# Weights and x laid out transposed by the host, and 12 instead of 9 attention chunks ahead of the expert loop

### What is the reference?

```python
xn = layernorm(x)
# attention branch: linear attention, causal, no softmax
xa = layernorm(xn) * ln_g + ln_b
q, k, v = split(xa @ w_qkv + b_qkv)
k = k * sigmoid(xa @ w_gate + b_gate)
q, k = elu(q) + 1, elu(k) + 1
num = (mask * (q @ k.T)) @ v
den = sum(q * cumsum(k), -1) + 1e-6
attn = num / den @ w_proj + b_proj
# expert branch: top 2 of 8, weights renormalised
s = softmax(xn @ gate_w.T);  w, idx = top_k(s, 2);  w = w / sum(w)
ffn = sum over the 2 experts e of  w_e * ((silu(xn @ w1[e].T) * (xn @ w3[e].T)) @ w2[e].T)
out = x + attn + ffn
```

### Which lines change?

The host lays out x and all of w1, w3, w2 and the v part of w_qkv transposed, and the six bias and gain vectors as one array. The kernel reads these and drops the transposes of them with their copies; only k is still transposed on TensorE. The gate weights are read first, and each group of x is read twice, transposed and plain. The order of VectorE's work at the head changes, and EARLY goes from 9 to 12.

```diff
-    EARLY = 9
+    EARLY = 12
@@ sync
+            sp.dma_start(gw_raw[:, :], gate_w).then_inc(gw_in, 16)
             for g in range(NG):
+                sp.dma_start(xT[:, g * GW:(g + 1) * GW], xT_in[:, g * GW:(g + 1) * GW]).then_inc(xT_in_sem[g], 16)
                 sp.dma_start(acc[:, 4 * g:4 * g + 4, :], x_t[:, 4 * g:4 * g + 4, :]).then_inc(x_in[g], 16)
-                if g == 1:
-                    sp.dma_start(gw_raw[:, :], gate_w).then_inc(gw_in, 16)
-            for dst, src in ((wqkv, w_qkv), (wgate, w_gate), (wproj, w_proj)):
+            sp.dma_start(cols[:, :], vectors).then_inc(params_in, 16)
+            for dst, src in ((wqkv, w_qkv), (wgate, w_gate), (wproj, w_proj), (wvT, wvT_in)):
                 sp.dma_start(dst[:, :], src).then_inc(params_in, 16)
             sp.wait_ge(pad_set, 1)
             sp.dma_start(sorted_rows[:, :].rearrange("(p j) c -> p j c", p=P), pad_rows).then_inc(pad_stored, 16)
-            vectors = [b_qkv[0:D], b_qkv[D:2 * D], b_gate, ln_g, ln_b, b_qkv[2 * D:3 * D]]
-            for i, vec in enumerate(vectors):
-                sp.dma_start(cols[:, i:i + 1], vec.rearrange("(p o) -> p o", o=1)).then_inc(params_in, 16)
...
-            sp.dma_start(w1_raw[:, :, :], w1.rearrange("e h d -> (e h) d").rearrange("(n p) d -> p n d", p=P)).then_inc(w1_in, 16)
-            sp.dma_start(w3_raw[:, :, :], w3.rearrange("e h d -> (e h) d").rearrange("(n p) d -> p n d", p=P)).then_inc(w3_in, 16)
-            sp.dma_start(w2_raw[:, :, :], w2.rearrange("e d h -> d e h")).then_inc(w2_in, 16)
+            sp.dma_start(w13T[:, :, :], w13T_in.rearrange("d (w c) -> d w c", w=2)).then_inc(w13_in, 16)
+            sp.dma_start(w2T[:, :, :], w2T_in.rearrange("(c p) n -> p c n", p=P)).then_inc(w2_in, 16)
@@ scalar
-            turned_x(0)
-            turned_x(1)
-            std_of(0)
-            turned_x(2)
             act.wait_ge(gwT_ready, 1)
             nc.scalar.copy(gwT[:, :], bank[7][:, 0:E]).then_inc(gwT_set, 1)
-            turned_x(3)
+            std_of(0)
             std_of(1)
@@ vector
+            for step in range(3):
+                centred(step)
             stats_of(0)
-            stats_of(1, between=centred)
+            best_of(0)
+            stats_of(1)
+            rstd_of(0)
+            best_of(1)
+            rstd_of(1)
             stats_of(2)
-            rstd_of(0)
+            best_of(2)
             stats_of(3)
-            rstd_of(1)
-            best_of(0)
-            best_of(1)
-            best_of(2)
             best_of(3)
...
-            for n in range(W3_ACT, NFLAT):
-                dve.wait_ge(w3_ready, n - W3_ACT + 1)
-                ts, dst, rows = weight_tiles(NFLAT + n)
-                nc.vector.tensor_copy(dst, bank[6 + n % 2][0:rows, 0:len(ts) * P]).then_inc(w3_set, 1)
...
+            dve.wait_ge(w13_in, 16)
             attend(0, EARLY)
@@ tensor
-            for g in range(NG):
-                if g == NG - 1:
-                    pe.wait_ge(gw_c_set, 1)
-                    nc.tensor.transpose(bank[7][:, 0:E], gw_c[:, :], ident[0:E, 0:E]).then_inc(gwT_ready, 1)
-                turn_x(g)
+            pe.wait_ge(gw_c_set, 1)
+            nc.tensor.transpose(bank[7][:, 0:E], gw_c[:, :], ident[0:E, 0:E]).then_inc(gwT_ready, 1)
+            pe.wait_ge(gwT_set, 1)
             for g in range(NG):
                 logits_of(g)
...
-            for n in range(W3_ACT, NFLAT):
-                pe.wait_ge(weights_in(NFLAT + n), 16)
-                if n >= W3_ACT + 2:
-                    pe.wait_ge(w3_set, n - W3_ACT - 1)
-                transpose_to(bank[6 + n % 2], *weight_tiles(NFLAT + n)[0::2]).then_inc(w3_ready, 1)
-
-                if NG + n - W3_ACT < BESIDE:
-                    turn(NG + n - W3_ACT)
```

More of the change, by code:

```diff
@@ L22, with build @@
 RING = 6
-def build(nc, x, w_qkv, b_qkv, w_gate, b_gate, w_proj, b_proj, ln_g, ln_b, gate_w, w1, w3, w2, out):
+def build(nc, x, xT_in, w_qkv, wvT_in, w_gate, w_proj, vectors, b_proj, gate_w, w13T_in, w2T_in, out):
     _, T, D = x.shape
-    E, HID, _ = w1.shape
+    E = gate_w.shape[0]
+    HID = w13T_in.shape[1] // (2 * E)
     assert D == P and T % (4 * P) == 0
@@ L50, in build @@
     NHC = len(HC)
-    WT = E * HID // P
     HP = NHC * P
-    assert E == 8 and E * HID % P == 0 and NS % RING == LOAD and NT * E == P
+    assert E == 8 and NS % RING == LOAD and NT * E == P
     STEPS = NS // RING
@@ L99, in build @@
         bp_row = sb("bp_row", [P, D])
-        w1_raw = sb("w1_raw", [P, WT, D])
-        w3_raw = sb("w3_raw", [P, WT, D])
-        w2_raw = sb("w2_raw", [P, E, HID])
+        y_back_rows = sb("y_back_rows", [P, NT * TOP_K, D])
         w13T = sb("w13T", [P, 2, E * HID])
@@ L129, in build @@
         kT = late[:, T:2 * T]
-        y_in = [raw[:, h * BACK * TOP_K:(h + 1) * BACK * TOP_K, :].rearrange("p (t k) d -> p t k d", k=TOP_K)
-                for raw in (w1_raw, w3_raw) for h in range(NT // BACK // 2)]
+        y_in = [y_back_rows[:, h * BACK * TOP_K:(h + 1) * BACK * TOP_K, :].rearrange("p (t k) d -> p t k d", k=TOP_K)
+                for h in range(NT // BACK)]
         q_neg = xT[:, 0:2 * GW].rearrange("p (b t) -> p b t", b=2)
@@ L175, in build @@
         bp_in, params_in = sem("bp_in"), sem("params_in")
-        w1_in, w3_in, w2_in = sem("w1_in"), sem("w3_in"), sem("w2_in")
+        xT_in_sem = [sem(f"xT_in{g}") for g in range(NG)]
+        w13_in, w2_in = sem("w13_in"), sem("w2_in")
         pad_stored = sem("pad_stored")
@@ L188, in build @@
         bv_wide_set, minus_bq_set = sem("bv_wide_set"), sem("minus_bq_set")
-        wvT_ready, wvT_set, wvp_ready, wvp_set = (sem(n) for n in ("wvT_ready", "wvT_set", "wvp_ready", "wvp_set"))
+        wvp_ready, wvp_set = sem("wvp_ready"), sem("wvp_set")
         pad_zero, pad_zero_dve, pad_set = sem("pad_zero"), sem("pad_zero_dve"), sem("pad_set")
@@ L203, in build @@
         gwT_ready, gwT_set = sem("gwT_ready"), sem("gwT_set")
-        xT_ready, xT_set = sem("xT_ready"), sem("xT_set")
         logits_ready = sem("logits_ready")
@@ L212, in build @@
         turn_ready, turn_set = sem("turn_ready"), sem("turn_set")
-        w3_ready, w3_set = sem("w3_ready"), sem("w3_set")
         xn2T_ready, xn2T_set = sem("xn2T_ready"), sem("xn2T_set")
@@ L239, in build @@
         UP_BANK, LIN_BANK = bank[1:3], bank[3:5]
[L242 to L269, removed]
         def numerators(h, c1):
@@ L463, in std_of @@
                                      scale=1.0 + LN_EPS).then_inc(std2_set, 1)
-            def turned_x(g):
-                act.wait_ge(xT_ready, g + 1)
-                nc.scalar.copy(xT[:, g * GW:(g + 1) * GW], bank[g][:, :]).then_inc(xT_set, 1)
             def normed(g):
@@ L486, in _, with turned @@
             nc.scalar.activation(warm[:, 1:2], eps[:, :], ACT.Sigmoid)
[L488 to L495, removed]
+            def turned(n):
+                act.wait_ge(turn_ready, n + 1)
+                nc.scalar.copy(k_tok[:, 4 * n:4 * n + 4, :], bank[3 - n % 2][:, :].rearrange("p (t d) -> p t d", d=D)).then_inc(turn_set, 1)
             act.wait_ge(pad_set, 1)
@@ L502, in _ @@
             normed(2)
-            act.wait_ge(params_in, 16 * 9)
+            act.wait_ge(params_in, 16 * 5)
             nc.scalar.copy(bv_wide[:, :], cols[:, 5:6].to_broadcast([P, P])).then_inc(bv_wide_set, 1)
             nc.scalar.activation(minus_bq[:, :], cols[:, 0:1], ACT.Copy, scale=-1.0).then_inc(minus_bq_set, 1)
-            act.wait_ge(wvT_ready, 1)
-            nc.scalar.copy(wvT[:, :], bank[7][:, 0:D]).then_inc(wvT_set, 1)
             def gated(g):
@@ L528, in _ @@
             gained(3)
-            turned(0)
             gated(2)
-            turned(1)
             gated(3)
-            for i in range(2, BESIDE):
-                turned(i)
             for g in range(NG):
@@ L551, in _ @@
                 nc.scalar.activation(k_neg[:, g % 2, :], k_neg[:, g % 2, :], ACT.Exp).then_inc(k_exp_set, 1)
-                for i in FILL[g]:
-                    turned(i)
+                if g:
+                    turned(g - 1)
             act.wait_ge(expert_set, 1)
-            act.wait_ge(w3_set, NFLAT - W3_ACT)
+            act.wait_ge(w13_in, 16)
             _, e = nc.values_load_multi_w_load_instructions(
@@ L571, in scale @@
                                          scale=rden[:, c:c + 1]).then_inc(scaled_set, 1)
-            turned(LAST)
+            turned(NG - 1)
             nc.scalar.activation(warm[:, 4:5], eps[:, :], ACT.Silu)
@@ L626, in _, with stats_of @@
             nc.vector.memset(late[:, HALF:], 0.0).then_inc(pad_zero_dve, 1)
-            def stats_of(g, between=lambda t: None):
+            def stats_of(g):
                 dve.wait_ge(x_in[g], 16)
@@ L632, in stats_of @@
                     nc.vector.bn_stats(stats[:, t, :], acc[:, t, :]).then_inc(stats_set, 1)
-                    between(t - 4 * g)
                 for t in range(4 * g, 4 * g + 4):
@@ L868, in _ @@
             pe.wait_ge(ident_set, 1)
[L870 to L874, removed]
```

(79 more changed lines are left out.)

### What does the profiler show before the change?

How to read it: one execution, slowest core, us unless ns; L and a number is a source line. 1 busy time by engine, 2 the same in 40 slices (tenths; PEclk the granted TensorE clock), 3 DMA queues, 4 the chain that set the end, 5 groups by cost and what they waited for, 6 DMA issues and landing times.

```text
span 164.1 us, 3493 instructions
## 1 busy us (share of the span) xinstructions
PE 133.2 (81%) x1007; PEld 119.1 (73%) x1008; DVE 101.7 (62%) x310; ACT 75.2 (46%) x169; POOL 87.3 (53%) x106
## 2 busy tenths in 40 slices
PE   6699789999979800899999899999999999996000
PEld 2596456766769800799998799999999999896000
DVE  6976891748985600455659976656656656657860
ACT  3591759799989200234443334444444434404000
POOL 7570277777777770025439974444444444423750
PEclk9955799999999975599999999999999999999955
DMA  4996999512111213673431314314314313007970
GB/s 137 358 435 117 301 290 356 183 51 67 49 53 49 67 49 70 79 26 63 80 68 48 60 36 80 72 40 80 71 41 80 74 41 76 39 29 234 300 221 16
DMA packets 37771, 18.81 MB, mean 115 GB/s; under 512 B 28232, under 2 KB 34128, under 8 KB 37632
## 3 DMA queue, kind: packets, MB, share of 16 engines
q1 hardware_dynamic: 35616, 14.25, 36.0%
q0 software_dynamic: 2144, 4.43, 7.5%
HBM read 10.60 MB, written 8.07 MB: 114 GB/s over the span
## 4 chain that ended last, share of the span: by engine, by line
PE 49%; POOL 13%; DMA 11%; DVE 9%; issue 8%; ACT 3%; SPq 3%; DVEq 1%; POOLq 0%; ACTq 0%
PE bank L1050 27%; POOL sorted_rows L416 12%; PE bank L1057 11%; PE bank L880 4%; DVE wx L813 4%; DMA w_raw<-y_rows 4%; DMA acc<-in_L_attn_x 3%; PE bank L893 2%; PE bank L936 2%; DVE acc L292 2%; DMA sorted_rows<-row,slot 1%; DMA y_rows<-ys,meta 1%; DMA first_rows<-sorted_rows 1%; SPq L355 1%; ACT row L538 1%
## 5 line engine op out<-in xcount | busy, mean ns | idle before, releaser
L1050 PE MATMUL bank<-xsT,wx 128*128 128x128 f32 x432 | 56.4, 282 | 1.8 <-DVE xsT L819 1.0
L423 POOL DMA_INDIRECT y_rows<-ys,meta x35 | 34.3, 981 | 43.7 <-ACT ys L591 42.7
L1050 PEld LDWEIGHTS bank<-xsT,wx 128*128 128x128 f32 x432 | 52.5, 197 | 3.4 <-DVE xsT L819 1.6
L416 POOL DMA_INDIRECT sorted_rows<-row,slot x32 | 31.4, 980 | 11.4 <-issue 11.1
L824 DVE TENSOR_TENSOR gateT<-gateT,bank 128x384 f32<-128x384 f32 x36 | 19.7, 549 | 23.8 <-ACT gateT L582 23.4
L582 ACT ACTIVATE gateT<-bank 128x384 f32<-128x384 f32 x36 | 17.7, 491 | 35.4 <-PE bank L1050 33.8
L1057 PE MATMUL bank<-w2T,gateT 128*128 (+1 forms) x210 | 29.2, 275 | 0.0
L1057 PEld LDWEIGHTS bank<-w2T,gateT 128*128 128x128 f32 (+1 forms) x210 | 26.2, 192 | 0.0
L813 DVE COPY wx<-w13T 128x704 f32 x35 | 23.3, 664 | 3.5 <-issue 3.0
L591 ACT ACTIVATE ys<-bank,meta 128x128 f32<-128x128 f32 x35 | 12.9, 368 | 10.0 <-PE bank L1057 9.8
L570 ACT ACTIVATE xT<-bank,rden 128x128 f32<-128x128 f32 x16 | 4.7, 365 | 18.1 <-DVE rden L777 18.1
(11 more groups left out here) (132 smaller groups left out, 197.9 us busy)
## 6 DMA issues: line engine op xcount, KB each, us to landing
sorted_rows<-late SPq DMA_DIRECT2D x1, 2535.0 KB, 9.8
xs<-sorted_rows SPq DMA_DIRECT2D x52, 48.0 KB
w_raw<-y_rows SPq DMA_DIRECT2D x8, 256.0 KB, 5.4
w_raw<-in_L_ffn_w SPq DMA_DIRECT2D x1, 1408.0 KB, 14.4
acc<-in_L_attn_x SPq DMA_DIRECT2D x4, 256.0 KB, 3.6
out<-acc SPq DMA_DIRECT2D x8, 128.0 KB, 2.4
y_rows<-ys,meta POOLq DMA_INDIRECT x35, 2.2
sorted_rows<-row,slot POOLq DMA_INDIRECT x32, 2.3
```

The lines of the kernel that those rows point to most:

```text
L416: nc.gpsimd.indirect_dma_start(out=sorted_rows[:, :], out_offset=bass.IndirectOffsetOnAxis(ap=slot[:, k, t:t + 1], axis=0), in_=row[k][:, ...
L423: nc.gpsimd.indirect_dma_start(out=y_rows[:, :], out_offset=bass.IndirectOffsetOnAxis(ap=meta[:, j, 0:1].bitcast(U32), axis=0), in_=ys[:, ...
L1050: last = nc.tensor.matmul(dst[u % 2][:, cs], wx[:, u % 2, w, cs], xsT[:, u % 3, :], start=True, stop=True)
```

### How fast was the old version?

| | us |
|---|---|
| time, median of 3 runs (165.7 to 167.45) | 165.86 |
| time of the profiled execution | 165.88 |
| its span in the profile | 164.1 |
| PE busy | 133.2 (81%) |
| DVE busy | 101.7 (62%) |
| POOL busy | 87.3 (53%) |
| ACT busy | 75.2 (46%) |
| granted TensorE clock, mean | 0.91 |

### What did the forecast say?

Up to 61.67 us one chain was taken to set the time: reading x, VectorE's expert picks, slot counting, and GpSimd's 32 serial scatters. Sum: 165.86 - 1.1 (head) - 0.1 (end) = 164.7 us, range 163.2 to 166.4.

### What happened to the run time?

The edit cost 1.3% of the run time.

The kernel with the change takes 167.48 us (median of 31 runs, 166.11 to 168.96) against 165.86 us before (31 runs, 164.07 to 167.92). The ratio is 1.0126, with a 95% interval of 1.0104 to 1.0148: slower by 1.3%, outside the range that was given.

What follows compares the result with a forecast made beforehand.

Steps and rivals of the forecast that it cites:

- a fixed spacing, 1.285 us: Before the expert loop: GpSimd's 32 row scatters follow each other every 1.285 us whatever TensorE does, starting at 20.86.
- The transposes are off the chain: Beside the scatters: w1, w3 and w2 transposes run on TensorE, ScalarE and VectorE; removing them takes nothing off the chain.
- The head, 1.1 us: Start of the chain, before the scatters: VectorE's new order fills waits, less one new wait; gain about 1.1 us.
- three waits for logits: VectorE at the head: waits of 0.76 + 0.75 + 0.75 = 2.26 us, to be filled by statistics of later groups.
- one new wait of 1.2 us: VectorE at the head: first logits wait behind gate_w's centring, transpose and copy, and four logits matmuls; costs 1.2 us.
- The end, 0.1 us: After the loop: three attention chunks fewer on VectorE, but the last sums wait for y_rows; gain 0.1 us.
- The rival, 168.5 us: Head and loop start: pad rows landing late and half clock give 168.5 us; slower by over 1% had chance 0.11.
- the store of the pad rows: Before the first scatter: 1 MB more read ahead, 2.9 us; if landing after the slots, scatters start about 2.0 us later.
- 1 us more at half clock: Start of the expert loop, within the rival: TensorE's longer idle time costs 1 us more at half clock.

### Why was the prediction wrong?

**What was forecast.** 164.7 us, 1.2 below the kernel before, with the gain at the head. Measured were 167.48 us against 165.86.

**The main cause, and the step that failed.** The chain up to the expert loop runs over 32 scatters, indirect DMAs that GpSimd issues one after the other, and the prediction gave them a fixed spacing, 1.285 us, "whatever TensorE does". The spacing became 1.351 us, because the length of a scatter depends on VectorE. With the transposes of the weights gone, the q and k stage on VectorE ran 4.7 us earlier and with another period, and four scatters started 0.10 to 0.17 us after its sum for k, which reads two tiles of SBUF; each took 1.35 to 1.42 us instead of 0.96. With two more in the attention stage the scatters took 41.87 us from first to last start instead of 39.85, and the loop began 1.23 us later although the scatters had begun 0.78 us earlier.

This was shown by taking the conflict away. With the first operands of both sums read from PSUM, where the matmuls write (bias, ReLU and gate left out), the changed kernel took 166.12 us instead of 167.48, the last scatter started at 60.03 instead of 61.95 us, and scatters that started 0.10 and 0.19 us into the sums took 0.96. With the whole computation, q and k kept in PSUM for these sums, all scatters of that stage took 0.95 or 0.96 us and the kernel 165.87 us; the changed kernel was not run beside it, so the trace bears this out and the time alone does not. The same edit in the kernel before brought nothing (165.58 against 165.61 us), as none of its scatters was held in that stage.

The page "SBUF — State Buffer" of the Trainium skill, section "Who interferes with whom", says that a VectorE instruction with two SBUF inputs contends with a GpSimd instruction that reads SBUF, and that the one that comes second is blocked until the first is done. The traces agree: the scatters were longer by what was left of the VectorE operation less about 0.12 us, and not at all where one input was in PSUM.

**The transposes are off the chain.** The prediction said that removing them takes nothing off the chain. Right: TensorE was busy 9.3 us less and nothing came off the time. What was missed is that when work leaves the engines off the chain, what stays there moves, and the moved work met the chain.

**The head, 1.1 us.** The prediction took off VectorE's three waits for logits, 2.26 us, and put one new wait of 1.2 us in their place. The 1.2 did not follow from its own parts, of which the logits matmuls alone were put at 1.7. Between the two profiles the slots came 0.91 us earlier and the first scatter 0.78. So the sum was near, but by luck: the new wait was another, 1.73 us for the first group of x, which is read behind its transposed twin (issued at 1.68 instead of 0.79 us and there at 6.2 instead of 3.7); and one profile of the kernel before was a weak base. In two other profiles of it, with edits that leave the head alone, the first scatter started at 19.21 and 19.29 us, 0.8 earlier than in the changed kernel (20.08). Against those the head lost as much as it won against the first. In the two the last group of x was there sooner, the logits matmuls began at 7.4 us instead of 8.25, and the first two groups of logits came 0.86 us apart instead of 1.71; from 9 to 18 us the granted clock was 0.50 in all three. The changed kernel and its variants had the last group of top-two searches at 13.70 to 13.86 us in every profile, the kernel before at 14.72, 13.07 and 13.15.

**The end, 0.1 us, and 12 early chunks.** The prediction gave the three chunks moved ahead of the loop 0.1 us. Right that they hardly show in the time: the changed kernel with 9 early chunks took 167.4 us, and the kernel before with 12 took 165.56.

**The rival, 168.5 us.** As the strongest way to be slower the prediction named the store of the pad rows, which lands behind 1 MB more of reads and would start the scatters 2.0 us later, with 1 us more at half clock at the start of the loop. These terms add up to 168.8 (165.86 + 2.0 + 1 - 0.1), not 168.5. It named the side on which the time ended, but not the reason. The landing of the pad rows (19.79 us) did hold the first scatter, by 0.13 us and not by 2; with their store moved ahead the kernel took 167.08 us. The microsecond at half clock did not come in the profile of the changed kernel: the first two tiles took 4.51 us against 4.49. It can come: with 9 early chunks they took 5.46 us, and in the kernel before with 12 also 5.46. The idle time of TensorE before them, 15.5 and 5.6 us there, 13.0 and 8.4 us in the changed kernel and the one before, does not order these times.

**What stays open.** Of the 1.26% that the change costs, the variant with the PSUM operands gives back 0.7 points and is still 0.56% slower than the kernel before (interval 0.05% to 1.08%). The scatters that the attention sums still hold and the head, which gains nothing on the average of the three profiles, may be the rest, but neither was tried alone. Nor does a microsecond at the last scatter always reach the end: in the kernel before with 12 early chunks the last scatter started 1.73 us earlier than in the kernel before, and the span was 164.0 us against 164.1. From the start of the last scatter to the end of the span lie 103.4 to 105.0 us in three profiles of the kernel before and its variants and 103.35 to 104.95 in five of the changed kernel and its variants. The start of the loop and the landing and reading of y_rows differ among them, and why was not looked for.

### What carries over to other kernels?

When the chain runs over DMAs that GpSimd issues, look at the length of each one, not at their mean, and lay the starts of the long ones beside VectorE's timeline: here operations that read from SBUF alone held them, and the same operation with one input in PSUM did not. A stage off the chain may shift into such a conflict when anything around it gets faster, and if its period fits, it will hit again and again, as it did here four times in a row. Before taking credit for a gain of 1 us at the head, see how much that head varies between profiles of the same kernel.

### What did the runs show of the hardware?

- A scatter by GpSimd (128 rows of 520 bytes, 0.96 us) that starts 0.03 to 0.33 us into a VectorE operation on two SBUF tiles takes up to 1.42 us; the delay is the rest of that operation less about 0.12 us. A scatter that starts together with it (0.00 to 0.02 us), or in its last 0.1 us, takes 0.96. An operation with a single SBUF input (k_neg, 0.43 us) held a scatter in the same way, by 0.10 us: it started at 29.45 and VectorE's operation at 29.25. With its input in PSUM it did not: in the kernel before with q and k kept in PSUM a scatter that started 0.22 us into it took 0.95 us.
- A conflict can lock itself in: a period of 2.92 us on VectorE met 1.66 + 1.26 us on GpSimd, so that every second scatter was held.
- The store of the pad rows was issued at 9.10 instead of 4.79 us, and behind 1 MB more of reads; it landed about 5 us later (19.79 against 4.79 + 9.8 = 14.6).
